# Absolute sums of the FFN weights in an 8-core transformer block: from one ScalarE instruction a chunk to two on VectorE

## The diff under test

The absolute value and the row sum of a chunk are taken by two VectorE instructions in place of one ScalarE activation with an accumulator. The waits for a free buffer and for the last chunk of a weight now go by VectorE's semaphore.

```diff
@@ emit_fold
     w_red = st("vector", lambda e: e.reduce_sum(out=accw[:, 128:129],
                                                 in_=accw[:, 0:128], axis=AX.X),
-               waits=[(sSE, w_last)])
+               waits=[(sVE, w_last)])
@@ emit_scale
-            first_w = ([(sSE, wfree)] if i >= 3 else
+            first_w = ([(sVE, wfree)] if i >= 3 else
...
+            st("vector", lambda e, slot=slot: e.scalar_tensor_tensor(
+                out=slot, in0=slot, scalar=-1.0, in1=slot,
+                op0=ALU.mult, op1=ALU.max),
+               waits=[(sW, wld)])
             scale_state["se"][i] = st(
-                "scalar", lambda e, slot=slot, col=col: e.activation(
-                    out=slot, in_=slot,
-                    func=AF.Abs, accum_out=accw[:, col:col + 1]),
-                waits=[(sW, wld)] + ([(sVE, scale_state["w_red"])]
-                                     if col == 0 and i > 0 else []))
+                "vector", lambda e, slot=slot, col=col: e.reduce_sum(
+                    out=accw[:, col:col + 1], in_=slot, axis=AX.X))
```

## The computation

```python
def weight_quant(w):
    scale = 1.0 / jnp.clip(jnp.mean(jnp.abs(w)), EPS, None)
    return jnp.clip(jnp.round(w * scale), -1, 1) / scale
...
mod = (_silu(L0_c) @ L0_wmod).reshape(L0_c.shape[0], 6, 1, -1)
...
h = _layernorm(x, axis=-1) * (1 + ca) + sa
x = x + ga * _L0_attn_ref(h, wq, wk, wv, wo)     # 16 heads of 128, rotary, softmax
h = _layernorm(x, axis=-1) * (1 + cb) + sb
x = x + gb * _L0_ffn_ref(h, w1, w2, w3)          # bitlinear: int8 activations, ternary weights
```

## Where the time went without the edit

| what | value |
|---|---|
| time, median of 2 runs | 8685.05 us (8635.66 to 8734.45) |
| profiled execution, its own time | 8755.4 us |
| its span (slowest core, number 5) | 8753.8 us |
| spans of the 8 cores | 8597.9 to 8753.8 us |
| PE / ACT / DVE busy | 42% / 35% / 33% of the span |
| chain that ended last: ACT / DMA / DVE / PE | 21% / 20% / 20% / 20% |
| chunk instructions (line 623) | 1191.9 to 3306.5 us |

### Profiler output for the unedited kernel

One profiled execution on the slowest core, in us unless ns is written; L12 is line 12 of the kernel. 1 busy time (PEld: TensorE's weight loads), 2 busy tenths in 40 slices (PEclk: granted clock), 3 DMA queues, 4 the chain that ended last, 5 costly groups with the idle time before them and its releaser, 6 DMA issues.

```text
span 8753.8 us, 57949 instructions; the slowest of 8 cores (8597.9 to 8753.8 us)
## 1 busy us (share of the span) xinstructions
PE 3700.4 (42%) x12896; PEld 1475.7 (17%) x12896; DVE 2874.9 (33%) x4177; ACT 3055.8 (35%) x4011; POOL 43.9 (1%) x76
## 2 busy tenths in 40 slices
PE   0288254544645453610366656662111111154545
PEld 0033022211222121200122222221000000011111
DVE  3022421212111121147433333334666666511111
ACT  0000434343334432126433333333555555422222
POOL 2000000000000000000000000000000000000000
PEclk7577577876767675755677877786555555577876
DMA  9976023334232423210122222221111111133333
GB/s 141 131 192 192 20 82 116 98 95 127 71 111 82 130 91 97 80 55 21 44 87 87 87 87 87 87 87 38 33 33 33 33 33 33 45 106 105 104 103 104
DMA packets 444817, 740.24 MB, mean 85 GB/s; under 512 B 51203, under 2 KB 198662, under 8 KB 442368
## 3 DMA queue, kind: packets, MB, share of 16 engines
q1 hardware_dynamic: 440256, 694.60, 25.9%
q0 software_dynamic: 4224, 41.95, 4.0%
HBM read 727.53 MB, written 84.06 MB: 93 GB/s over the span
## 4 chain that ended last, share of the span: by engine, by line
ACT 21%; DMA 20%; DVE 20%; PE 20%; issue 8%; SPq 6%; another core or an unknown queue 3%; DVEq 1%; ACTq 1%
DMA wfl<-w 12%; DVE sm L261 6%; ACT tmpb L255 5%; DMA rbc<-w 4%; PE ps L1422 4%; PE ps L420 4%; PE ps L690 3%; PE ps L717 3%; DVE ternB L1193 2%; ACT sgntmp L1186 1%; ACT terntmp L1179 1%; ACT sgntmp L1183 1%; ACT sgntmp L1188 1%; ACT terntmp L1391 1%
## 5 line engine op out<-in xcount | busy, mean ns | idle before, releaser
L1422 PE MATMUL ps<-q3c,ternA 128*128 128x512 bf16 x2048 | 770.1, 554 | 1946.5 <-DVE ternA L1399 1946.4
L255 ACT ACTIVATE tmpb<-sm,consts 128x512 f32<-128x512 f32 x1120 | 808.5, 722 | 173.6 <-DVE sm L261 119.8
L261 DVE SCALAR_TENSOR_TENSOR sm<-tmpb,sm 128x512 f32<-128x512 f32 x1120 | 774.9, 692 | 206.7 <-ACT tmpb L255 135.8
L1210 PE MATMUL ps<-q,ternA 128*128 128x512 bf16 x2048 | 573.0, 449 | 359.5 <-DVE ternB L1193 359.5
L1422 PEld LDWEIGHTS ps<-q3c,ternA 128*128 128x128 bf16 x2048 | 255.3, 130 | 2460.9 <-issue 2414.8
L420 PE MATMUL ps<-mring,smt 128*128 128x512 f32 x768 | 451.7, 760 | 424.4 <-DMA mring<-wmod 316.6
L820 PE MATMUL ps<-qsb,ksb 128*128 128x512 bf16 x512 | 223.1, 448 | 934.3 <-ACT esb L831 849.0
L1391 ACT ACTIVATE terntmp<-wfl,wsc 128x512 f32<-128x512 f32 x256 | 184.6, 721 | 1156.1 <-DMA wfl<-w 1070.1
L1399 DVE TENSOR_TENSOR ternA<-terntmp,sgntmp 128x512 bf16<-128x512 f32 x256 | 177.2, 692 | 1203.5 <-ACT sgntmp L1396 1199.4
L1221 PE MATMUL ps<-q,ternB 128*128 128x512 bf16 x2048 | 452.5, 379 | 0.0
L1190 DVE TENSOR_TENSOR ternA<-terntmp,sgntmp 128x2048 bf16<-128x2048 f32 x64 | 146.7, 2292 | 796.9 <-ACT sgntmp L1183 709.3
(11 more groups left out here) (199 smaller groups left out, 4717.6 us busy)
## 6 DMA issues: line engine op xcount, KB each, us to landing
wfl<-w SPq DMA_DIRECT2D x1024, 256.0 KB, 4.4
mring<-wmod SPq DMA_DIRECT2D x384, 256.0 KB, 6.0
rbc<-w SPq DMA_DIRECT2D x256, 256.0 KB, 4.2
wfl<-w SPq DMA_DIRECT2D x512, 128.0 KB, 2.4
q3c<-q3s SPq DMA_DIRECT2D x384, 128.0 KB, 2.2
xst<-x2s SPq DMA_DIRECT2D x32, 512.0 KB, 3.8
hs<-hch SPq DMA_DIRECT2D x128, 128.0 KB, 1.7
hch<-hs SPq DMA_DIRECT2D x128, 128.0 KB, 2.4
```

The source lines that it names most:

```text
L255: sws[j] = st("scalar", lambda e, ch=ch, src_u=src_u: e.activation(out=ch["bb"], in_=src_u, func=AF.Sign, bias=consts[:, 8:9]), waits=[(sV ...
L261: e.scalar_tensor_tensor(out=ch["tb"], in0=ch["bb"], scalar=-(k / 2.0), in1=src_u, op0=ALU.mult, op1=ALU.add),
L1210: e.matmul((psU0 if th == 0 else psU1)[:, 0:512], tA[:, kc * 128:(kc + 1) * 128], q12[:, kc * OWN + th * 512: kc * OWN + (th + 1) * 512], ...
L1422: tsl=tsl: e.matmul(psx[:, 0:512], tsl[:, di * 128:(di + 1) * 128], qsl[:, th * 512:(th + 1) * 512], start=(k3 == 0), stop=(k3 == NFC - 1)),
```

## Forecast, written ahead of the run

The prediction took VectorE's two passes a chunk to set attention's pace, with loads keeping up. Heads (58 us) and last fold (about 15 us) gave +73 us, plus some 15 us for late loads: 8770 us, range 8640 to 8880.

## Timing with the edit

The kernel now needs 0.62% more time.

| | before | changed |
|---|---|---|
| time, median | 8693.01 us (40 runs) | 8747.91 us (41 runs) |
| ratio, 95% interval | | 1.0062 [1.0043, 1.0082] |
| profiled execution, its own span | 8753.8 us | 8717.2 us |
| ScalarE / VectorE busy | 3055.8 / 2874.9 us | 2614.8 / 3814.4 us |

The changed kernel is 0.6% slower, some 55 us: no change beyond 2%.

What follows compares the result with a forecast made beforehand.

Steps and rivals of the forecast that it cites:

- A 2.65 us pace, 63.6 us a head: Attention chunks on VectorE: passes of 1.225 and about 1.22 us, 0.1 us between instructions, 24 chunks a head.
- Loads that keep up: Attention's three weight buffers: a round of 2.65 + 4.5 = 7.2 us stays under three chunks' 7.95 us.
- The strongest way to a clearly slower kernel: Late loads stop VectorE, chunks slip to 3.0 us, 8 us more a head, 8900 us; slower by over 2%: 0.13.
- 15 us that the forecast added for late loads: Allowance of some 15 us on top of the attention sum of +73 us, for weight chunks arriving late.
- Only one half hidden: Attention: first query half's exponentials, some 14 us, run beside chunks; second half's row sums wait for VectorE's copy behind them.
- 1.9 us each, 45.5 us a head: Pace of the 384 attention chunks on ScalarE before the change, without first-chunk waits and two folds inside heads.
- 8.1 us of ScalarE's idle time: Wait before each head's first chunk in attention, left out when reckoning the chunk pace before the change.
- 3.6 us longer: An attention head goes from 45.5 + 14.7 + 14.1 = 74.3 us to 63.6 + 14.3 = 77.9 us; 16 heads make 58 us.
- The 15 us for the last head's fold: Last attention head: a chain of small transfers near 20 us now lies wholly ahead of the copy, about 15 us more.
- The sum for attention: Attention stage: 58 us for 16 heads and about 15 us for the last fold, +73 us.

## Looking back

### Why the prediction was right

**The main cause.** The change takes a head's 24 chunks off ScalarE, where they stood ahead of the exponentials, and puts them on VectorE as two passes of 1.226 and 1.220 us. That lengthens a head's chunks from 48.5 to 63.9 us and hides only one of the two query halves behind them, because VectorE's copy of the first half's row sums stands behind the 24 chunks and TensorE waits for it (845.4 us in 16 waits). Over 16 heads, on four cores of equal clock, the chunks cost 246.7 us more and the first half's exponentials give 224.7 us back. Both parts were shown by taking one away. With a single pass of 1.220 us the kernel took 8518 us (0.9761 of before). With that one copy made by ScalarE it took 8504 us (0.9782 of before). Either one turns the 0.6% loss into a gain of about 2% (the intervals run from 1.7% to 3.1%).

As the code reads, that wait is stricter than the data need: the second half's row sums go to another PSUM buffer (`psH`) than the first half's (`psG`), and what must be read out before is the copy of the previous head's second half. Waiting for that one instead might have freed the second half with all copies left on VectorE; no run tried it.

**A 2.65 us pace, 63.6 us a head: right.** The forecast doubled a 512-column reduce and took a 1024-column tensor operation of another stage for the first pass. The trace shows 2.65 us and, on four cores, 63.9 us. One instruction starts 0.10 us after the one before it ends. The Trainium skill, "VectorE: DVE Perf Modes", section "The TRN2 errata", gives (N+151)/0.96 ns for a float32 tensor-tensor add; for N = 1024 that is an estimate of 1.224 us, and the traces agree: 1.225 us for the tensor-tensor operation before, 1.226 us for the multiply-maximum pass of that shape. The Trainium skill, "VectorE: DVE Perf Modes", section "Rules for kernel authors", says to keep down the number of VectorE operations rather than the semaphores between them; the run with one pass agrees on the number of operations (8518 us against 8748), and no run here tries the semaphores.

**Loads that keep up: right.** The forecast reckoned 7.2 us for a buffer's round against 7.95 us of work on three chunks. With half of every load left out the changed kernel still took 8736 us, and its chunks 63.6 us a head, while the kernel before fell to 8488 us. The strongest way to a clearly slower kernel, chunks slipping to 3.0 us through late loads, did not come about. Nor did most of the 15 us that the forecast added for late loads: the chunks took 63.9 us a head against the reckoned 63.6, which is 5 us in 16 heads.

**Only one half hidden: right.** The forecast read from the program's order that the copy of the first half's row sums waits behind the chunks. In the timeline it starts 0.1 us after the last chunk, and the second half's copy 14.45 us after it, against 14.06 before.

**The size: one term too low, and some luck.** The forecast gave the chunks before 1.9 us each, 45.5 us a head; they took 48.5 on cores 0 to 3. It had taken 8.1 us of ScalarE's idle time off each head as the wait for the first chunk, a number read from a single head. Over the 16 heads of that core the wait was 6.1 us on average (98 us in all, 0.1 us in each of the last two heads), so 2 us a head more of the idle time lay between the chunks, and the core's chunks took 47.7 us; on cores 0 to 3 they took 0.8 us more again. The forecast set them against 63.6 us and made a head 3.6 us longer. In fact a head is 0.9 us longer (63.9 us of chunks, 0.1 to the first copy and 15.1 to the end of the second, against 48.5, 15.1 and 14.7 us). The 15 us for the last head's fold were right: 16.7 us now stand ahead of its copy beyond its chunks, against 2.0 us before, +14.7. Two terms that the forecast did not have fill part of the gap: the wait for the first chunk grew by 8.6 us (8.0 of it in the last two heads, where ScalarE could begin before VectorE had finished the rotation), and the projections by 9.8 us, for a cause that was not tried. The sum for attention was +73 us and came to 16 x 0.9 + 14.7 + 8.6 + 9.8, about +47. With the growth outside attention told below, the kernel lies at 8748 us, inside the range of 8640 to 8880 and on the side to which the forecast leaned. That the forecast of 8770 us came within 22 us is in part luck: the 43 us too many for the heads and the 15 us for late loads were offset by some 28 us that it did not have (8.6, 9.8 and about 10 us in the FFN).

### What to carry to other kernels

Before moving work to the idler engine, look at what stands behind it in that engine's order: here one 0.68 us copy behind 64 us of chunks decided whether half or all of the exponentials were hidden. Compare the pace of the work on its new engine with the pace at which its data come: an engine that waited 460 us for loads had slack to lose, and two passes used it up and more. Busy shares (VectorE at 33%) say nothing of either.

### What was not expected

The first FFN stage, whose code the change does not touch, was longer in every kernel with two VectorE passes: from its first to its last matmul 1763, 1768 and 1763 us (changed, copy on ScalarE, half the loads; median of 8 cores of one profiled execution each), against 1753, 1753 and 1751 us in the kernel before, the one with one pass, and the kernel before with half the loads. A repetition of its loop takes 27.7 to 27.8 us against 27.5. It makes some 10 of the 55 us. Its cause was not tried and stays open; that the loads of this stage land after a median of 4.9 to 5.2 us in the slower kernels and 4.8 in the faster ones, on the cores looked at, may be cause or consequence.

The two profiles differ by more than the 55 us of the medians: on cores 0 to 3 the spans grew by 87 us, of which 47 are in attention, 10 in the first FFN stage and 23 ahead of attention, in code that the change does not touch. That first part took 1038 to 1089 us in the six profiled executions (medians of 8 cores), 1066 in the changed kernel and 1040 in the same kernel with half of the loads, which leave it alone; so its 23 us are put down to the execution and not to the change.
